# Guards on GpSimd, scaling of the feed-forward tokens on ScalarE, an early Gelu table load and a new instruction order in a two-layer transformer kernel

## What was changed

Four things are done. (1) `first_table` runs a Gelu on one value per partition into a scratch column after the first diagonal, so that the table load of Gelu no longer stands behind the wait for the first `up` and the last `turn`. (2) The ten guards (two of the tokens, eight of hidden groups) move from VectorE to GpSimd and get tiles and semaphores of their own. (3) The scaling of the normalised tokens, one VectorE instruction of 512 columns, becomes four ScalarE instructions of 128 columns, and `rounded_x` waits for them. (4) The lists of all engines and of the loads are in a new order. The products of zeros fall from 89 to 86 and are placed elsewhere. The lists are cut here to the parts around the feed-forward block and to those that the prediction speaks of.

```diff
+        first_gelu = take("first_gelu", [P, 1])
...
-        XQ, DQ = 9, 4
+        XQ, SQ, DQ = 7, 3, 4
...
+        f_guarded = take("f_guarded", [P, KF])
+        f_xguarded = take("f_xguarded", [P, KD])
...
         class ffn_act:
             def gelu(act, t, g):
                 act.wait_ge(ffn_up, t * NG + g + 1)
                 if t:
-                    act.wait_ge(ffn_scale, ((t - 1) * NG + g) * DQ + 1)
+                    act.wait_ge(ffn_scale, ((t - 1) * NG + g) * SQ + 1)
                 else:
                     act.wait_ge(prep_T, UNITS)
                 act.activation(f_act[:, a:b, :], bank[g][:, 0:(b - a) * P].rearrange("p (k c) -> p k c", c=P),
                                ACT.Gelu, scale=1.0 / (FP8_MAX * FP8_MAX)).then_inc(ffn_gelu, 1)
 
+            def first_table(act):
+
+                act.wait_ge(ones_ready, 3)
+                act.activation(first_gelu[:, :], eps_power[:, 0:1], ACT.Gelu)
+
+            def scaled_x(act, t):
+                act.wait_ge(ffn_xq, t * XQ + 3)
+                if t:
+                    act.wait_ge(ffn_xq, t * XQ)
+                for c in range(KD):
+                    last = act.activation(f_x[:, c, :], f_n[:, c, :], ACT.Copy, scale=f_xinv[:, c:c + 1])
+                last.then_inc(ffn_xscaled, 1)
+
             def diagonal_x(act, t):
-                act.wait_ge(ffn_xq, t * XQ + 4)
+                act.wait_ge(ffn_xguard, t + 1)
                 if t:
                     act.wait_ge(ffn_xT, t)
                 for c in range(KD):
-                    last = act.activation(f_xdiag[:, c, :], ident, ACT.Copy, scale=f_xabs[:, c:c + 1])
+                    last = act.activation(f_xdiag[:, c, :], ident, ACT.Copy, scale=f_xguarded[:, c:c + 1])
                 last.then_inc(ffn_xdiag, 1)
 
             def diagonal_d(act, t, g):
                 a, b = GROUPS[g]
                 n = t * NG + g
-                act.wait_ge(ffn_scale, n * DQ + 4)
+                act.wait_ge(ffn_guard, n + 1)
                 if n >= 2:
                     act.wait_ge(ffn_dT, n - 1)
                 else:
                     act.wait_ge(prep_T, UNITS)
                 for c in range(a, b):
-                    last = act.activation(f_diag[:, g % 2, c - a, :], ident, ACT.Copy, scale=f_abs[:, c:c + 1])
+                    last = act.activation(f_diag[:, g % 2, c - a, :], ident, ACT.Copy, scale=f_guarded[:, c:c + 1])
                 last.then_inc(ffn_diag, 1)
 
             def scaled(act, t, g):
 
                 n = t * NG + g
-                act.wait_ge(ffn_scale, n * DQ + 3)
+                act.wait_ge(ffn_scale, n * SQ + 3)
                 act.wait_ge(ffn_gelu, n + 1)
                 if t:
                     act.wait_ge(ffn_dq, ((t - 1) * NG + g) * DQ + DQ)
...
                 if t:
                     act.wait_ge(updated["ffn"], t)
                 act.activation(f_e, bank[7][:, :], ACT.Copy, scale=1.0 / (FP8_MAX * FP8_MAX)).then_inc(ffn_e, 1)
+
+        class ffn_pool:
+            def guarded_x(pool, t):
+                pool.wait_ge(ffn_xq, t * XQ + 1)
+                if t:
+                    pool.wait_ge(ffn_xdiag, t)
+                pool.tensor_scalar(f_xguarded[:, :], f_xabs, LEAST, None, ALU.max).then_inc(ffn_xguard, 1)
+
+            def guarded(pool, t, g):
+                a, b = GROUPS[g]
+                n = t * NG + g
+                pool.wait_ge(ffn_scale, n * SQ + 1)
+                if t:
+                    pool.wait_ge(ffn_diag, (t - 1) * NG + g + 1)
+                pool.tensor_scalar(f_guarded[:, a:b], f_abs[:, a:b], LEAST, None, ALU.max).then_inc(ffn_guard, 1)
 
         class ffn_dve:
             def scales_x(dve, t):
...
                     for projected, count in ((attn_q, 3 * T), (attn_kx, T), (attn_vx, T)):
                         dve.wait_ge(projected, count)
                 else:
-                    dve.wait_ge(ffn_xdiag, t)
+                    dve.wait_ge(ffn_xguard, t)
                 normalise(dve, "ffn", t, f_n[:, :, :].rearrange("p g c -> p (g c)"))
                 dve.wait_ge(norm["ffn"], t * NORM + NORM)
                 dve.tensor_reduce(f_xabs, f_n[:, :, :], AX.X, ALU.max, apply_absolute_value=True).then_inc(ffn_xq, 1)
...
                 dve.tensor_scalar(f_xscale, f_xabs, LEAST, 1.0 / FP8_MAX, ALU.max, ALU.mult).then_inc(ffn_xq, 1)
                 done(2)
                 dve.reciprocal(f_xinv, f_xscale).then_inc(ffn_xq, 1)
-                dve.tensor_scalar(f_xabs, f_xabs, LEAST, None, ALU.max).then_inc(ffn_xq, 1)
 
             def rounded_x(dve, t):
                 def done(k):
                     dve.wait_ge(ffn_xq, t * XQ + k)
-                done(3)
-                dve.tensor_tensor(f_x[:, :, :], f_n[:, :, :], spread(f_xinv), ALU.mult).then_inc(ffn_xq, 1)
-                done(5)
+                dve.wait_ge(ffn_xscaled, t + 1)
                 dve.tensor_scalar(f_xpower[:, :, :].bitcast(U16), upper(f_x[:, :, :]), 0x7F80, None,
                                   ALU.bitwise_and).then_inc(ffn_xq, 1)
-                done(6)
+                done(4)
                 dve.tensor_scalar(f_xpower[:, :, :], f_xpower[:, :, :], LOWEST_EXPONENT, ROUNDER, ALU.max, ALU.mult)\
                    .then_inc(ffn_xq, 1)
-                done(7)
+                done(5)
                 dve.tensor_tensor(f_x[:, :, :], f_x[:, :, :], f_xpower[:, :, :], ALU.add).then_inc(ffn_xq, 1)
-                done(8)
+                done(6)
                 if t:
                     dve.wait_ge(ffn_xT, t)
                 dve.tensor_tensor(f_xq[:, :, :], f_x[:, :, :], f_xpower[:, :, :], ALU.subtract).then_inc(ffn_xq, 1)
...
                 n = t * NG + g
 
                 def done(k):
-                    dve.wait_ge(ffn_scale, n * DQ + k)
+                    dve.wait_ge(ffn_scale, n * SQ + k)
                 dve.wait_ge(ffn_gelu, n + 1)
                 if t:
-                    dve.wait_ge(ffn_diag, (t - 1) * NG + g + 1)
+                    dve.wait_ge(ffn_guard, (t - 1) * NG + g + 1)
                 dve.tensor_reduce(f_abs[:, a:b], f_act[:, a:b, :], AX.X, ALU.max, apply_absolute_value=True)\
                    .then_inc(ffn_scale, 1)
                 done(1)
...
                    .then_inc(ffn_scale, 1)
                 done(2)
                 dve.reciprocal(f_inv[:, a:b], f_scale[:, a:b]).then_inc(ffn_scale, 1)
-                dve.tensor_scalar(f_abs[:, a:b], f_abs[:, a:b], LEAST, None, ALU.max).then_inc(ffn_scale, 1)
 
...
         @block.sync
...
-            load.context(sp, 0)
...
+            load.raw(sp, 4)
+            load.experts_a(sp)
+            load.raw(sp, 3)
             load.store_largest(sp, 1)
+            load.store_largest(sp, 2)
+            load.experts_b(sp)
             load.spread_largest(sp, 0)
-            load.experts_a(sp)
+            load.context(sp, 0)
             load.spread_largest(sp, 1)
-            load.raw(sp, 3)
...
+            load.biases(sp)
             load.result(sp, 0)
...
         @block.gpsimd
...
             inverse_deviation(pool, "ffn", 0)
+            ffn_pool.guarded_x(pool, 0)
             prep.rounded(pool, 13)
+            ffn_pool.guarded(pool, 0, 0)
+            ffn_pool.guarded(pool, 0, 1)
+            ffn_pool.guarded(pool, 0, 2)
+            ffn_pool.guarded(pool, 0, 3)
             inverse_deviation(pool, "ffn", 1)
+            ffn_pool.guarded_x(pool, 1)
+            ffn_pool.guarded(pool, 1, 0)
+            ffn_pool.guarded(pool, 1, 1)
+            ffn_pool.guarded(pool, 1, 2)
+            ffn_pool.guarded(pool, 1, 3)
 
         @block.tensor
...
+            attn_pe.turn_p(pe, 1, 0)
             attn_pe.output(pe, 0, 5)
-            prep.turn(pe, 11)
+            attn_pe.turn_p(pe, 1, 1)
             attn_pe.output(pe, 0, 6)
+            attn_pe.turn_p(pe, 1, 2)
             attn_pe.output(pe, 0, 7)
             attn_pe.output(pe, 0, 8)
             attn_pe.output(pe, 0, 9)
             attn_pe.output(pe, 0, 10)
             attn_pe.output(pe, 0, 11)
-            attn_pe.turn_p(pe, 1, 0)
-            attn_pe.turn_p(pe, 1, 1)
-            attn_pe.turn_p(pe, 1, 2)
             attn_pe.turn_p(pe, 1, 3)
-            prep.turn(pe, 12)
             attn_pe.attend(pe, 1, 1)
             attn_pe.attend(pe, 1, 2)
             attn_pe.attend(pe, 1, 3)
             attn_pe.attend(pe, 1, 0)
-            warm(pe, ffn_xq, 6, 0, 4)
+            prep.turn(pe, 11)
+            warm(pe, ffn_xguard, 1, 0, 2)
             attn_pe.output(pe, 1, 0)
+            prep.turn(pe, 12)
+            attn_pe.output(pe, 1, 1)
+            attn_pe.output(pe, 1, 2)
+            attn_pe.output(pe, 1, 3)
             ffn_pe.turn_x(pe, 0)
-            attn_pe.output(pe, 1, 1)
+            attn_pe.output(pe, 1, 4)
+            prep.turn(pe, 13)
             ffn_pe.up(pe, 0, 0)
-            prep.turn(pe, 13)
             ffn_pe.up(pe, 0, 1)
             ffn_pe.up(pe, 0, 2)
             ffn_pe.up(pe, 0, 3)
-            attn_pe.output(pe, 1, 2)
-            attn_pe.output(pe, 1, 3)
```

(170 more changed lines are left out.)

158 lines of the change are left out of this document (73 added, 85 removed).

## The program it belongs to

```python
def _quant_dequant_fp8(x):            # FP8_MAX = 448, CHUNK = 128
    xr = x.reshape(M, K // CHUNK, CHUNK)
    amax = jnp.max(jnp.abs(xr), axis=-1, keepdims=True)
    scale = jnp.maximum(amax, 0.0001) / FP8_MAX
    q = (xr / scale).astype(jnp.float8_e4m3fn)
    return (q.astype(jnp.float32) * scale).reshape(M, K)

# _L1_ffn_ref: tokens of 512, hidden width 1792
W0d = _quant_dequant_fp8(W0); W1d = _quant_dequant_fp8(W1)
Xd = _quant_dequant_fp8(X0.astype(bfloat16))
D = gelu(Xd @ W0d.T + bias0).astype(bfloat16)
E = _quant_dequant_fp8(D) @ W1d.T + bias1

x = x + tanh(g_xattn[0]) * _L0_xattn_ref(_layernorm(x), ctx, ctx)     # mix
x = x + tanh(g_ffn[0]) * _L0_ffn_ref(_layernorm(x), A, B, Wq, keys)   # moe
x = x + tanh(g_xattn[1]) * _L1_xattn_ref(_layernorm(x), ctx, ...)     # attn
x = x + tanh(g_ffn[1]) * _L1_ffn_ref(_layernorm(x), W0, bias0, W1, bias1)  # ffn
```

## Baseline

| | before |
|---|---|
| time, median of 3 runs | 195.63 us (194.32 to 195.79) |
| the profiled execution's own time | 192.7 us |
| span of its slowest core (all cores) | 190.9 us (189.5 to 190.9) |
| granted TensorE clock, all cores | 0.995 to 1.0 |
| TensorE busy | 177.4 us (93%), of which products of zeros 26.8 us (89 matmuls) |
| VectorE busy | 151.2 us (79%) |
| ScalarE busy | 121.1 us (63%) |
| GpSimd busy | 36.9 us (19%) |
| chain that ended last, share of the span | PE 59%, ACT 11%, DVE 10% (its longest pieces) |
| attention's last output product of tile 1 ends | 161.6 us |
| feed-forward `up` of tile 1 begins | 170.7 us |
| TensorE's waits in the trace, largest | 1.6 us in the first 10 us, then 1.0 or less each |

### Its profile

One profiled execution on the slowest core, in us unless ns is written; L12 is line 12 of the kernel. 1 busy time (PEld: TensorE's weight loads), 2 busy tenths in 40 slices (PEclk: granted clock), 3 DMA queues, 4 the chain that ended last, 5 costly groups with the idle time before them and its releaser, 6 DMA issues.

```text
span 190.9 us, 3074 instructions; the slowest of 8 cores (189.5 to 190.9 us)
## 1 busy us (share of the span) xinstructions
PE 177.4 (93%) x975; PEld 110.9 (58%) x975; DVE 151.2 (79%) x353; ACT 121.1 (63%) x378; POOL 36.9 (19%) x39
## 2 busy tenths in 40 slices
PE   7699898999899999998999999899987999999991
PEld 2226252334745795995798997754743545545460
DVE  1988989799596798957499979989685698946981
ACT  2546944310643645696895999997485797528981
POOL 1150040104105006344004422300504000100000
PEclk9999999999999999999999999999999999999999
DMA  5867899897011220344789773224000000000002
GB/s 157 260 181 220 218 329 276 133 328 276 0 57 48 64 64 2 86 82 99 116 285 353 124 118 52 28 64 102 0 2 0 3 0 0 0 0 3 0 2 110
DMA packets 11851, 20.24 MB, mean 106 GB/s; under 512 B 3258, under 2 KB 3515, under 8 KB 11836
## 3 DMA queue, kind: packets, MB, share of 16 engines
q1 hardware_dynamic: 11836, 20.05, 39.6%
HBM read 19.41 MB, written 0.64 MB: 105 GB/s over the span
## 4 chain that ended last, share of the span: by engine, by line
PE 59%; ACT 11%; DVE 10%; issue 3%
PE bank L784 11%; PE bank L726 9%; PE bank L734 4%; PE bank L740 4%; ACT u_scaled L284 4%; PE bank L559 4%; PE bank L579 4%; PE bank L996 3%; PE bank L325 3%; PE bank L811 2%; PE bank L773 2%; ACT a_o L891 2%; PE bank L792 2%; PE bank L413 2%; ACT a_o L869 2%
## 5 line engine op out<-in xcount | busy, mean ns | idle before, releaser
L313 POOL TENSOR_TENSOR u_power<-u_scaled,u_power 128x1024 bf16<-128x1024 f32 x14 | 29.8, 2130 | 91.1 <-DVE u_scaled L307 91.1
L284 ACT ACTIVATE u_scaled<-u_raw,prep_small 128x128 f32<-128x128 bf16 x112 | 34.7, 391 | 12.2 <-DVE prep_small L275 7.5
L1176 PE MATMUL bank<-zeros 128*128 128x512 bf16 x89 | 26.8, 419 | 2.6 <-POOL zeros L1318 1.0
L784 PE MATMUL bank<-wo,a_o 128*128 128x512 f32 x48 | 22.2, 601 | 1.1 <-ACT a_o L869 1.0
L726 PE MATMUL bank<-a_nT,wqkv 128*128 128x128 f32 x192 | 22.4, 276 | 0.0
L726 PEld LDWEIGHTS bank<-a_nT,wqkv 128*128 128x128 f32 x192 | 21.8, 192 | 0.1
L333 DVE SCALAR_TENSOR_TENSOR w<-w,bank 128x1024 fp32r<-128x1024 bf16 x14 | 17.0, 1217 | 4.9 <-PE bank L325 4.6
L269 DVE TENSOR_REDUCE u_largest<-u_raw 128x8 bf16<-128x1024 bf16 x14 | 16.9, 1211 | 4.5 <-DMA u_raw<-in_W 4.5
L1176 PEld LDWEIGHTS bank<-zeros 128*128 128x128 bf16 x89 | 7.6, 106 | 20.7 <-issue 9.4
L307 DVE TENSOR_TENSOR u_scaled<-u_scaled,u_power 128x1024 f32<-128x1024 f32 x14 | 17.1, 1220 | 0.2
L784 PEld LDWEIGHTS bank<-wo,a_o 128*128 128x128 f32 x48 | 8.6, 190 | 9.9 <-issue 8.1
(11 more groups left out here) (151 smaller groups left out, 325.0 us busy)
## 6 DMA issues: line engine op xcount, KB each, us to landing
u_raw<-in_W SPq DMA_DIRECT2D x14, 256.0 KB, 5.9
w<-unit_largest SPq DMA_DIRECT2D x14, 256.0 KB, 7.9
wqkv<-in_Wqkv SPq DMA_DIRECT2D x1, 3072.0 KB, 19.9
wo<-in_Wo SPq DMA_DIRECT2D x1, 3072.0 KB, 19.1
wqkv<-in_Wqkv SPq DMA_DIRECT2D x1, 1536.0 KB, 13.1
low_a<-in_A SPq DMA_DIRECT2D x1, 1024.0 KB, 9.6
low_b<-in_B SPq DMA_DIRECT2D x1, 1024.0 KB, 13.0
xs<-in_x SPq DMA_DIRECT2D x2, 256.0 KB, 4.9
```

What stands on the lines that cost most here:

```text
L284: last = act.activation(u_scaled[:, u % SCALED, c, :], u_raw[:, r, c, :], ACT.Copy, scale=u_inv[:, r, c:c + 1])
L313: pool.tensor_tensor(power, u_scaled[:, u % SCALED, :, :], power, ALU.subtract).then_inc(prep_q, 1)
L784: last = pe.matmul(bank[4][:, :], a_o[:, k, :, :], wo[:, k, :], start=(k == 0), stop=(k == WO_CHUNKS - 1))
L1176: pe.matmul(bank[free][:, :].rearrange("p (k c) -> p k c", c=P), zeros, zeros.unsqueeze(1).broadcast_to([P, 4, P]), start=True, stop=True)
```

## Expected

VectorE bounds to about 40 us, TensorE to 161.6, then tile 1's VectorE, ScalarE and TensorE chain. Terms +0.7 - 0.3 + 0.8 - 0.9 - 1.8 = -1.5 us, from 195.6 to 194.1 us; range 190.8 to 197.6 us.

## Timing with the edit

Run time went down by 0.65%.

| | before | after |
|---|---|---|
| time, median of the runs taken side by side (23 each) | 194.32 us | 193.04 us |
| ratio of after to before, 95% interval | | 0.9935 (0.991 to 0.9959) |
| profiled execution, its own time | 192.7 us | 192.86 us |
| span of its slowest core, median of the eight cores | 190.9, 190.3 us | 190.6, 188.9 us |

A forecast was written before the change was run, and what follows sets the result against it.

The forecast's parts named there:

- two terms of the step to tile 1's tokens: Tile 1, update to turned tokens: a full group's rounding in a half group's place loses 0.8 us, scaling on ScalarE 0.7.
- a gain of over 1%: Whole kernel: the outcome of ending faster by over 1%, given a chance of 0.41.
- The attention order wins back waits of TensorE, 1.8 us: Attention stage: ScalarE's weight scaling, spread between copies TensorE awaits, wins back waits of 1.0, 0.7 us and smaller; perhaps 1.8 together.
- the output products end 0.9 us sooner: Output products: transposes of units 11 and 12 fill TensorE's wait, one turn of hidden values leaves the path; 0.9 us gained.
- The early stage stays as it is: Early stage: unit 3's scales come sooner on VectorE, a transposed unit later; no change in time.
- the slow rival: Start: unit 3's scales await a load, VectorE passes on 2 to 3 us, attention wins little; 197.8 us, slower-by-over-1% chance 0.25.
- A full group's rounding stands where a half group stood, 0.8 us lost in tile 1: Tile 1, between statistics and normalising: 2.2 us of rounding replaces about 1.4 us, 0.8 us lost.
- Scaling the tokens on ScalarE costs the chain 0.7 us: Tile 1's chain: VectorE's 0.69 us becomes four ScalarE copies of about 1.28 us together plus a hand-over, some 0.7 us more.
- The guards on GpSimd give back 0.3 us in the last chain: Last chain: four of the ten guards leave VectorE, each giving back about 0.1 us; 0.3 us saved.
- The early table load is worth nothing: Feed-forward: Gelu's table leaves ScalarE's way by 1.28 us, but TensorE has products until 161.6 us; nothing counted.
- The operator changes cost about 0.4 us together, whatever the order: Feed-forward: token scaling +0.7 us, guards -0.3 us and early table nothing, priced as terms separate from the order's.

## Looking back

### Why the sum came out right, and which of its steps were wrong

The forecast was 194.1 us against 195.6, a gain of 1.5 us; measured were 193.04 against 194.32 us, a ratio of 0.9935 (0.991 to 0.9959), a gain of 1.3 us. The gain in the attention was foreseen with its mechanism. That the sum came so near is in good part luck, for two terms of the step to tile 1's tokens were wrong by 1.2 and 1.4 us in opposite directions. Nor did a gain of over 1% come, which had been given the highest chance, 0.41.

The main cause is the new order of the calls in the expert and attention stages. From the start of the mixer's update of tile 0 to the start of the attention's update of tile 1 the kernel took 127.0 us before and 124.0 after, on the median core. The order alone gives that: with no operator changed, and the addition of weight unit 13 moved behind the rounding of tile 0's tokens, the two parts of this stretch took 100.3 and 23.8 us, in the changed kernel 100.3 and 23.7, and in the kernel before 101.1 and 25.9. But the order also costs: 0.5 us at the start, and 2.0 us from tile 1's update to the copy of its turned tokens (8.4 to 10.4 us). So that kernel's median core ends only 0.4 us sooner than before (189.8 against 190.2 us), and its ratio of 0.9966 (0.992 to 1.0011) is not clear of 1. The scaling on ScalarE takes 0.7 of the 2.0 us back. Together, -3.0 + 0.5 + 2.0 - 0.7 = -1.2 us, beside the 1.3 us by which the median core's span fell (190.2 to 188.9).

Step by step:

- *The attention order wins back waits of TensorE, 1.8 us, and the output products end 0.9 us sooner by transposes that fill a wait and one turn of hidden values moved behind them.* Right in mechanism; of the 3.0 us measured the sizes were mixed up. TensorE's idle time and its products of zeros fell from 8.2 to 5.7 us, and one turn of hidden values, 0.4 us, moved behind the stretch. By parts (core 4 before, core 5 after) idle time and zeros fell by 1.1 us in the attention up to the update of tile 0, where 1.8 had been forecast; by 0.7 between the two updates, with the turn 1.1, where 0.9 had been forecast; and by 0.8 between the mixer's and the experts' update of tile 0, where nothing had been. That the stage between the attention updates is shorter by as much as 2.2 us comes about because the transposes of tile 1's probabilities were also moved out of it, into the stage before.
- *The early stage stays as it is.* Wrong by 0.5 us: the mixer's first update began at 34.3 us in place of 33.8 on the median core. The scales of weight unit 3 (1.7 us) now stand ahead of it on VectorE, and a multiplication of a transposed unit (1.2 us) behind; that exchange is the 0.5 us. The loads that the slow rival counted on arrived in time.
- *A full group's rounding stands where a half group stood, 0.8 us lost in tile 1.* This step failed, by 1.2 us. Up to the normalising it looks right: from the update to there it took 2.97 us before (160.84 to 163.81) and 3.70 after (158.29 to 161.99). But the half group had not gone; it stands a few instructions later in the same step. So the whole full group, 2.1 us, was added, and with no operator changed the new order lengthened the step by 2.0 us.
- *Scaling the tokens on ScalarE costs the chain 0.7 us.* This step failed too, in sign. With the scaling alone put back on VectorE the step from tile 1's update to the copy of its turned tokens took 10.4 us in place of 9.7. (That kernel ran at 1.0008 of before, in place of 0.9935; 0.7 us of those 1.4 is shown to be the scaling's; beside it four cores ran at a lower granted clock, 0.87 to 0.91 for 10 us, in a stretch without any edit.) The forecast added 1.28 us of ScalarE and took 0.69 off VectorE as if VectorE had nothing else to do; but the half group, 1.4 us, now runs there beside the scaling. In the old order, with nothing beside it, the operator changes did lengthen the step, by 0.6 us (8.4 to 9.0). That is what the forecast had priced.
- *The guards on GpSimd give back 0.3 us in the last chain.* Wrong: from the copy of tile 1's tokens to the last update it is 17.7 us before and after. There the chain of after passes through ScalarE's diagonals and scalings at 176.7 to 180.5 us, so VectorE's relief ends in a wait. What the guard did do was not forecast: it holds a GpSimd instruction back (below).
- *The early table load is worth nothing.* Right: in the new order without it the load ran from 148.32 to 149.60 us, while the first product of `up` went on to 149.69.
- *The operator changes cost about 0.4 us together, whatever the order.* This idea behind the sum was wrong. In the old order they cost 2.6% (1.0262, 1.0211 to 1.0313), because tile 0's scaling waits on ScalarE behind the attended heads and TensorE waits 4.4 us for the tokens; behind that wait the granted clock fell to 0.61. In the new order, taken out, they leave a kernel 1.1% slower than before (1.0111, 1.0053 to 1.0169). Most of that second loss hangs on one instruction: with one addition on VectorE moved as well, the same kernel ran at 0.9966. (A smaller part is a lower granted clock of four cores, 0.86 to 0.92, in ten microseconds that no edit touched.)

That last loss has a mechanism of its own. With the new order and no operator changed, VectorE normalises tile 0's tokens just as GpSimd rounds weight unit 13, and the normalising takes 2.24 us in place of 0.55. The guard of these tokens, when it is on GpSimd ahead of that rounding, keeps it back, because it has to wait for the tokens. Exchanging just these two GpSimd lines in the changed kernel brought the 2.24 us back and raised the stage between the attention updates from 23.7 us to 24.4 on the cores that kept their granted clock, and to 26.0 or more on the four whose clock fell to 0.72 behind the wait; moving the addition that releases the rounding took the long normalising away again without the guard. In time the exchange is not clear of noise (0.9967, 0.9937 to 0.9996, against 0.9935, 0.991 to 0.9959).

It stays open how much each region of the new order would be worth by itself: kernels with one region in the old order had stalls of 5 to 9 us that belong to neither order.

### What to carry to other kernels

A move of work to another engine has no price of its own: ask what the relieved engine does in that time, and whether the order lets it. When you reorder, look at the pairs of VectorE and GpSimd instructions that come to run together, for their collision shows as a long instruction and not as idle time. And a small instruction that has to wait can be the fence that keeps a long one out of the way, so undo parts of such a change one at a time before you call them useless. Where a list is reordered, add up all that the engine does between the two ends of a step, before and after: a piece that seems to have been exchanged for another may only have moved a few lines on. And check a forecast term by term even when its sum comes true.

### What the runs showed of the hardware

VectorE and GpSimd exclude each other for some pairs. `TENSOR_SCALAR` from 128x512 f32 to bf16 took 2.24 us in place of 0.55 when a GpSimd `TENSOR_TENSOR` of 128x1024 had started 0.17 us ahead of it; it ended 0.29 us after the GpSimd instruction. A VectorE `TENSOR_TENSOR` of 128x512 took 1.62 us in place of 0.69 when it began while the rounding ran. The changed kernel still has such a case, hidden behind TensorE's output products: the last scaling of attention weights took 2.57 us in place of 0.69, 0.11 us behind the start of a rounding. It works the other way too: GpSimd's addition on 128x1 took 1.08 us beside VectorE's addition of 128x1024, and 0.19 us where that addition was moved away. A VectorE instruction with one operand in SBUF and one in a PSUM bank was not held up: this one of the changed kernel (core 5) took its usual time beside the same GpSimd rounding.

```profile
139.84 2.13 POOL L314 TENSOR_TENSOR u_power<-u_scaled,u_power 128x1024 bf16<-128x1024 f32 x1
```
```profile
139.78 1.20 DVE L334 SCALAR_TENSOR_TENSOR w<-w,bank 128x1024 fp32r<-128x1024 bf16 x1
```

The Trainium skill, page "SBUF — State Buffer", section "Who interferes with whom", has the rule for this: the two engines share one pair of ports as an exclusive lock. A VectorE instruction with two SBUF inputs contends with a GpSimd instruction that reads SBUF, one in a two-port mode contends with GpSimd, and whoever is first blocks the other for the whole instruction. The readings agree with it; that the `TENSOR_SCALAR` ran in a two-port mode no run here shows.

The granted clock of TensorE differed from core to core in one execution of one program. With nearly the same wait at the start (1.9 us on core 0, 1.5 on core 5) core 0 was granted 0.63 and core 5 the full 1.00 from 8 to 11 us, and core 0 ended 1.7 us later. The idle time alone does not tell which core falls. With the two GpSimd lines exchanged, core 0 was busy 5.20 of 6 us and kept 1.00, core 1 5.56 of 6 us and was granted 0.72. With the new order and no operator changed, core 5 was busy 0.20 of 3 us and kept 1.00, and core 2 1.32 of 3 us before it fell to 0.66.
